# Mixer of a four-layer graph kernel: tokens return behind the gating, the slices that stay are turned last, and the gathering's steps are written out

**Profile.** The page is one execution under the profiler, slowest core; times in us unless marked ns, Lnnn a source line. Parts: engine busy times, 40 slices in busy tenths (PEclk is TensorE's granted clock), DMA queues, the critical chain, the costliest instruction groups (busy, mean ns, idle before and its releaser), DMA issues. The chain is left out here.

```text
span 1123.2 us, 12066 instructions
## 1 busy us (share of the span) xinstructions
PE 1001.8 (89%) x3980; PEld 503.1 (45%) x3980; DVE 776.3 (69%) x1219; ACT 583.9 (52%) x1057; POOL 27.8 (2%) x44
## 2 busy tenths in 40 slices
PE   1788889999789779769999999899999999999996
PEld 1333333444456658624343443344444444445564
DVE  4333344544599662989988899998876699957742
ACT  3434433222589541685555554456656656645564
POOL 0000000000000010100000000000000020000000
PEclk9998999999899997969999999999999999999999
DMA  8999999997343385400000000000000999447884
GB/s 278 418 421 420 419 418 419 420 400 280 132 145 112 126 290 216 160 11 1 1 0 1 1 1 1 1 1 0 1 0 1 328 175 212 140 150 287 298 310 156
DMA packets 75071, 200.76 MB, mean 179 GB/s; under 512 B 7013, under 2 KB 21381, under 8 KB 66566
## 3 DMA queue, kind: packets, MB, share of 16 engines
q1 hardware_dynamic: 69158, 185.63, 43.6%
q0 software_dynamic: 5856, 14.42, 5.8%
HBM read 140.26 MB, written 17.83 MB: 141 GB/s over the span
## 5 line engine op out<-in xcount | busy, mean ns | idle before, releaser
L1775 PE MATMUL late_psum<-att_z,keep_x 128*128 128x512 f32 x1024 | 454.9, 599 | 14.0 <-DVE att_z L1571 9.7
L1542 ACT ACTIVATE att_z<-rows_r_rows,attn_token 128x2048 f32<-128x2048 f32 x127 | 265.8, 2094 | 193.3 <-PE late_psum L1775 193.3
L1571 DVE SCALAR_TENSOR_TENSOR att_z<-att_z,attn_token,masked_mask 128x2048 f32<-128x2048 f32 x127 | 297.2, 2346 | 41.9 <-ACT att_z L1542 40.8
L1775 PEld LDWEIGHTS late_psum<-att_z,keep_x 128*128 128x128 f32 x1024 | 191.3, 191 | 258.4 <-issue 230.1
L484 PE MATMUL gcn_acc<-gcnp_cols,gcnp_y 128*128 128x512 f32 x480 | 217.2, 610 | 42.3 <-DMA gcnp_cols<-in_adjT 40.6
L484 PEld LDWEIGHTS gcn_acc<-gcnp_cols,gcnp_y 128*128 128x128 f32 x480 | 91.7, 195 | 167.2 <-issue 163.1
L361 ACT ACTIVATE gcnp_rows<-gcnp_rows 128x1344 f32<-128x1344 f32 (+7 forms) x56 | 75.8, 1353 | 146.7 <-DMA gcnp_rows<-in_adj 146.2
L427 DVE TENSOR_SCALAR masked_mask<-gcnp_cols 128x2048 uint8<-128x2048 f32 x64 | 77.0, 1220 | 19.5 <-DMA gcnp_cols<-in_adjT 19.5
L1580 DVE TENSOR_SCALAR att_lower<-att_z,attn_token 128x2048 uint8<-128x2048 f32 x64 | 82.2, 1286 | 6.8 <-DVE att_z L1571 0.5
L2018 ACT ACTIVATE mlp_hT<-late_psum,masked_mask 128x64 f32<-128x64 f32 x256 | 56.2, 329 | 36.7 <-PE late_psum L2154 36.3
L2063 DVE COPY mlp_rows<-late_psum 128x256 f32<-128x256 f32 x64 | 27.1, 423 | 46.2 <-PE late_psum L2145 37.7
(11 more groups left out here) (330 smaller groups left out, 872.0 us busy)
## 6 DMA issues: line engine op xcount, KB each, us to landing
gcnp_cols<-in_adjT SPq DMA_DIRECT2D x64, 1024.0 KB, 10.5
mlp_picked<-masked_mask SPq DMA_DIRECT2D x60, 512.0 KB, 3.6
masked_mask<-in_L_ffn_WrT SPq DMA_DIRECT2D x2, 4096.0 KB, 18.6
masked_mask<-masked_mask POOLq DMA_DIRECT2D x2, 4096.0 KB, 39.7
gcnp_rows<-in_adj SPq DMA_DIRECT2D x12, 672.0 KB, 8.6
gcnp_rows<-in_adj SPq DMA_DIRECT2D x8, 928.0 KB, 10.2
gcnp_rows<-in_adj SPq DMA_DIRECT2D x8, 800.0 KB, 10.4
scat_swT<-swT_scratch SPq DMA_DIRECT2D x12, 512.0 KB, 5.0
```

Source lines behind the costliest of these rows:

```text
L1542: nc.scalar.activation(z[:, n % RING, :], core.r_rows[:, half * HALF:(half + 1) * HALF], ACT.Relu, scale=core.token[:, j, LOW:LOW + 1], bi ...
L1571: nc.vector.scalar_tensor_tensor(out=zn, in0=zn, scalar=core.token[:, j, HIGH:HIGH + 1], in1=core.mask[:, j, half * HALF:(half + 1) * HALF ...
L1775: last = nc.tensor.matmul(core.psum[:, ACC_BANKS[p][half][k], :], core.x[:, j, :], z[:, n % RING, k * BANK:(k + 1) * BANK], start=j == 0, ...
```

**Timings so far.**

| | us |
|---|---|
| median of 3 runs | 1128.63 |
| profiled execution | 1125.03 |
| its span | 1123.2 |
| TensorE busy | 1001.8 (89%) |
| VectorE busy | 776.3 (69%) |
| ScalarE busy | 583.9 (52%) |
| GpSimd busy | 27.8 (2%) |

**Computes.**

```python
fx = (x @ W_fx.T + b_fx).reshape(B, N, H, P).transpose(0, 2, 1, 3)
xm = (x @ W_x.T + b_x).reshape(B, N, H, P).transpose(0, 2, 1, 3)
sw = softmax((xm @ W_slice.T + b_slice) / temp, axis=-1)
st = einsum('bhnc,bhng->bhgc', fx, sw) / (sw.sum(2) + 1e-05)[..., None]
ot = _hydra(st, ...)
out = einsum('bhgc,bhng->bhnc', ot, sw)
x = x + out @ out_w.T + out_b

def _hydra(u, ...):
    zxbcdt = u @ in_w.T
    ...
    y = y + x_og * jnp.repeat(x_og @ fcD_w.T + Dp, P, axis=-1)
    yg = y * silu(z)
    yg = yg * rsqrt(mean(square(yg), -1, keepdims=True) + 1e-05) * norm_w
    return yg @ out_w.T
```

**Change tried.** Three things are edited. The 18 steps of the gathering are all written out, with constants in every wait and address. The return of twelve token tiles, issued by GpSimd, moves behind the gating product of `z` and waits for `YGT_READY` (VectorE's scaled copy of the transposed gated result) in addition to `XC_USED`. The four pairs that stay on the chip come last in `PAIR_ORDER` and not third to sixth, with `STAYING`, `STORE_SLOT` and `TURNS` to match: the two transposes that stood ahead of the output projection now follow it.

```diff
-    def steps(eng, step, own=None, per=0):
-
-        for k in range(2):
-            step(k, k)
-        with eng.Fori(0, (pairs - 4) // 4) as i:
-            if own:
-                own.enter(i, 4 * per)
-            for b in range(4):
-                step(4 * i + (b + 2), (b + 2) % 4, True)
-            if own:
-                own.leave((pairs - 4) // 4)
-        for k in range(pairs - 2, pairs + 2):
+    def steps(step):
+
+        for k in range(pairs + 2):
             step(k, k % 4)
...
-            with sp.Fori(0, pairs // 2) as i:
-                for b in range(2):
-                    u = 2 * i + b
-                    sp.wait_ge(sw_ready, u + 3)
-                    sp.dma_start(core.sw_dram[bass.ds(u, 1), :, :].rearrange("a p f -> p (a f)"), sw[:, b, HG:2 * HG]).then_inc(sw_stored[b], 16)
-                    sp.wait_ge(swT_ready, u + 2)
-                    sp.dma_start(core.swT_dram[bass.ds(2 * u, 1), :, :].rearrange("a p f -> p (a f)"), swT[:, b, :]).then_inc(swT_stored[b], 16)
+            for u in range(pairs):
+                b = u % 2
+                sp.wait_ge(sw_ready, u + 3)
+                sp.dma_start(core.sw_dram[u], sw[:, b, HG:2 * HG]).then_inc(sw_stored[b], 16)
+                sp.wait_ge(swT_ready, u + 2)
+                sp.dma_start(core.swT_dram[2 * u], swT[:, b, :]).then_inc(swT_stored[b], 16)
...
-                    ins = nc.vector.tensor_scalar(xn[:, m, q, 1:F], column(core.x, t)[:, 1:F], mean[:, bass.ds(t, 1)],
-                                                  rstd[:, bass.ds(t, 1)], ALU.subtract, ALU.mult)
+                    ins = nc.vector.tensor_scalar(xn[:, m, q, 1:F], core.x[:, t, 1:F], mean[:, t:t + 1],
+                                                  rstd[:, t:t + 1], ALU.subtract, ALU.mult)
...
-PAIR_ORDER = [PAIRS - 2, PAIRS - 1] + list(range(PAIRS - 2))
-
-TURNS = (2, 2, 2, 2, 2, 2, 2, 1, 1, 0)
+PAIR_ORDER = [PAIRS - 2, PAIRS - 1] + list(range(4, PAIRS - 2)) + list(range(4))
+
+TURNS = (2, 2, 2, 2, 2, 2, 2, 0, 2, 0)
...
-STAYING = range(2, 6)
-STORE_SLOT = {i: slot for i, slot in zip([k for k in range(PAIRS) if k not in STAYING], (0, 1, 2, 3, 0, 1, 2, 3, 1, 2, 3, 1))}
+STAYING = range(PAIRS - 4, PAIRS)
+STORE_SLOT = {i: slot for i, slot in zip([k for k in range(PAIRS) if k not in STAYING], (0, 1, 2, 3, 0, 1, 2, 3, 0, 1, 2, 3))}
...
-
-            pool.wait_ge(by_tensor, XC_USED)
-            pool.dma_start(core.x[:, 0:BACK_FIRST, :], core.x_kept[:, 0:BACK_FIRST, :]).then_inc(core.x_back[0], 16)
             pool.wait_ge(by_vector, Z_INVERTED)
             nc.gpsimd.tensor_tensor(z, z, z_e, ALU.mult).then_inc(z_gated, 1)
+
+            pool.wait_ge(by_tensor, XC_USED)
+            pool.wait_ge(by_vector, YGT_READY)
+            pool.dma_start(core.x[:, 0:BACK_FIRST, :], core.x_kept[:, 0:BACK_FIRST, :]).then_inc(core.x_back[0], 16)
```

More of the change, by code:

```diff
@@ L612, in keep_turned, with step @@
                 nc.scalar.activation(swT[:, b, :], turn_ps[:, :], ACT.Copy).then_inc(swT_ready, 1)
-            def step(k, m, inside=False):
-                if inside or k + 1 < pairs:
+            def step(k, m):
+                if k + 1 < pairs:
                     copy_turned(k + 1, (m + 1) % 2)
-                if inside or k < pairs:
+                if k < pairs:
                     exponentials(k, m % 2)
-                if inside or k >= 2:
+                if k >= 2:
                     keep_turned(k - 2, m % 2)
@@ L624, in _ @@
             copy_turned(0, 0)
-            steps(act, step)
+            steps(step)
         @block.vector
@@ L652, in divide, with step @@
                 nc.vector.tensor_tensor(heads(sw[:, b, :]), heads(e[:, b, :]), bcast_mid(inv[:, b, :], G), ALU.mult).then_inc(sw_ready, 1)
-            def step(k, m, inside=False):
-                if inside or k + 1 < pairs:
+            def step(k, m):
+                if k + 1 < pairs:
                     normalise(k + 1, (m + 1) % 4)
-                if inside or k < pairs:
+                if k < pairs:
                     maximum(k, m % 2)
-                if inside or 1 <= k <= pairs:
+                if 1 <= k <= pairs:
                     divide(k - 1, (m + 1) % 2)
@@ L668, in _ @@
             normalise(0, 0)
-            steps(dve, step, own, 3)
+            steps(step)
             dve.wait_ge(gath_done, 1)
@@ L715, in _ @@
             turn(0, 0)
-            steps(pe, step)
+            steps(step)
             nc.tensor.matmul(banks, core.zeros_b[:, 0:P], core.zeros_b[:, :], start=False, stop=True).then_inc(gath_done, 1)
```

**After the run.** New time over old: 0.9952, so close to no change.

The changed kernel takes 1122.99 us (median of 12 runs, 1118.55 to 1129.98) against 1128.65 us before (12 runs, 1125.0 to 1133.94). The ratio is 0.9952, with a 95% interval of 0.9935 to 0.997: faster by about half a per cent, 5.7 us by the medians. The profiled execution took 1120.78 us with a span of 1119.0.

The account below looks back on a forecast made before the run. VectorE was taken to pace the gathering, and TensorE's serial chain of small products to end the mixer. Gains of 2.0 + 3.9 + 3.2 + 1.0 less 1.0 make 9.1 us: 1119.5 us, from 1114 to 1125.

Parts of the forecast that it names:

- the band that was given 0.19: Whole kernel: a time within 0.5% of the kernel before, chance 0.19.
- Gathering, 2.0 us: Gathering on VectorE: constant waits take about 0.17 us off each of twelve loop divisions, 2.0 us in all.
- TensorE's idle time ahead of the projection, 3.9 us: Mixer: TensorE's 3.94 us idle ahead of the output projection goes, as no store or slice stands there; 3.9 us saved.
- The projection at full clock, 3.2 us: Mixer's output projection: its 32 products take 3.7 us at full clock where 6.93 stood; 3.2 us saved.
- 1.0 us for its neighbours: Mixer: other TensorE work at half clock gets faster too, an estimated 1 us saved.
- The price of the early stores, 1.0 us: Mixer: slices 4 to 11 wait for stores to reuse buffers, and copies precede ScalarE's exponentials; 1 us given back.
- the forecast's way to a slower kernel: Mixer: late stores stall ScalarE some 2.7 us in four reuse rounds, about 11 us, near 1135 us; slower, chance 0.05.
- The later return: Tokens' return, sent behind the chain's last gating step: should still land before the first scattered sum needs it.

**Why the forecast held, and which steps of it missed.**

The forecast was 1119.5 us, from 1114 to 1125, as the sum of 2.0 us from the gathering, 3.9 us from a wait of TensorE in the mixer, 3.2 and 1.0 us from TensorE's clock, less 1.0 us for new waits. The kernel took 1122.99 us (1128.65 before, ratio 0.9952, interval 0.9935 to 0.997). The direction and the range held; the clock's terms and the new waits did not, and both made the forecast too large. The chances were too bold: 0.76 for over 0.5% faster, while the measured 0.48% lies in the band that was given 0.19.

At the scatter's start the trace has 5.16 us of gain: 2.41 from the gathering, 4.30 from the wait and 0.87 from the projection, less 2.33 for the later gating and 0.09 behind the projection.

**The main cause.** TensorE no longer stands idle for about 4 us between the mixer's gating and its output projection. Before, it turned a slice there, and had to wait until ScalarE had copied an earlier slice, which itself waited for a store to DRAM. From the gating to the projection's first product 6.02 us passed before and 1.72 us now, 4.3 us less. With the new order of the slices, and the tokens' return left where it was, TensorE also idled only 0.52 us ahead of the projection (1123.88 us, gathering written out). With the tokens' later return and the old order, ScalarE's wait for a store fell from 4.32 to 2.03 us and TensorE's stall from 3.78 to 1.49 us (1122.4 us): the return had crowded the stores. With neither, but the gathering written out, the stall stood as before and the kernel took 1126.74 us. So the order is enough to remove the wait, and the return halves it. Which half carries more of the total time is not shown: counted from the mixer's start to the attention's first product, either one alone gained at most 0.4 us over the kernel with only the gathering written out, and both together 3.6.

**Gathering, 2.0 us: held.** Before, the hardware loop's twelve divisions each idled 0.22 us; with constant waits no idle is listed. The mixer starts 2.41 us earlier, 0.38 of which was there when the slice logits began (300.77 and 300.39); with this part alone it started 2.06 us earlier, with 0.21 of it there at the logits. The time of the whole kernel can't resolve it: 1126.74 against 1127.11 us.

**TensorE's idle time ahead of the projection, 3.9 us: held**, at 4.3 us with the turned slice itself. The forecast had two slices turned there; it was one (four transposes at 420.24 us), and the other stood behind the projection already (427.85).

**The projection at full clock, 3.2 us, and 1.0 us for its neighbours: missed.** The step assumed that the clock would stay up once the long stall was gone. The projection took 6.06 us (6.93 before), 0.9 us less. The stretch from the output products to the scatter was 0.75 us shorter, but the two slices that now stand between the projection and the output products took 1.91 us at half clock where one took 1.06, so nothing was left of that. Only in the scatter's first products, behind the stretch that the forecast counted, did the full clock give 1.66 us (7.41 where 9.07 stood). The clock hung on smaller gaps of TensorE, of 0.3 to 0.8 us between 410 and 416.7 us and perhaps of 2.1 us near 403: with thirteen idle products put into three of these gaps, and nothing else changed, the projection took 3.79 us and the kernel 1119.0 us. In the same products the clock was 0.50 without the filling and 1.00 with it. The Trainium skill, in "TensorE: Matmul & The Clock Gate", section "What's actually happening", says that the array is throttled by default and that activity releases it; this pair of traces agrees. The forecast had the stretch's clock from the trace and asked only which stall would go, not which gaps would stay.

**The price of the early stores, 1.0 us: too small.** Twelve slices pass through four buffers, and a copy to a buffer waits until the buffer's last store has landed. The first store was issued at 391.39 us and the copy that reuses its buffer began at 397.52, 6.1 us later. The Trainium skill, in "DMA: Bandwidth & Descriptors", section "Two DMAs through the same engine are not ordered", names the full completion count as the point at which the data has landed; the kernel's copies wait for that count. ScalarE waited 4.42 and then 1.80 us for stores with the mixer's exponentials behind it in its queue. The first of these cost little, as ScalarE had idled 4.24 us at this place before, for TensorE's transposes; the second is the price. The gating came 2.33 us later in the mixer than before (28.50 against 26.17), and with eight buffers instead of four it was back at 26.41 us. Four stalls of 2.7 us, the forecast's way to a slower kernel, didn't come: the later copies waited 0.5 to 0.9 us for their stores.

With eight buffers the clock stayed up too: the projection took 3.79 us, the scatter started 5.33 us earlier than in the changed kernel, and the kernel took 1118.0 us (ratio 0.992, 0.989 to 0.9949). By the medians that is 9.1 us less than the kernel before on the same chip (1127.11 us). That this is the forecast's own sum is luck: the forecast had taken 1.0 us off for the stores, and the interval reaches from 5.7 to 12.4 us.

**The later return: held.** The forecast said that the tokens, though sent later, would be back before the first scattered sum needs them. That sum followed the scatter's first product by 3.87 us (427.38 to 431.25), and ended its wait with TensorE's products.

What stays open: which of TensorE's gaps cost the clock, in the changed kernel and in that with eight buffers; and why only 3.5 of the latter's 5.33 us are left at the attention's first product. In the scatter both wait for turned weights from DRAM (3.77 and 3.79 us), and the products behind that wait took 6.40 us with eight buffers where 5.29 stood, which is 1.1 us of it.

**What to carry to other kernels.**

When a chain of small products moves, look at what else waits in the same queues: a copy that must wait for a buffer's store delays every exponential behind it in ScalarE's queue, and a ring must span the time from copy to landed store, not only the number of slices in flight. Here that was about 9 us: the first copy ended at 388.48 us, its store was issued at 391.39, behind loads in SP's queue, and the buffer was free by 397.52. No run issued the store sooner. Don't book a stretch's half clock as gained because one stall goes; look at all of TensorE's gaps ahead of it, and if they can't be closed, try to fill them. And where a kernel's total varies by several us through the clock of another stage, read the change at the first instruction of the next stages in the trace, at more than one of them: here a gain at the scatter's start was not yet one at the attention's.

**What the runs showed of the hardware that was not expected.**

Idle work pays: thirteen products of 512 columns on zeros, which take about 3.3 us of TensorE's time by the timeline (1.89 + 0.81 + 0.61), brought 32 products from 6.06 to 3.79 us and the scatter's first product from 40.86 to 37.97 us after the mixer's start. In the changed kernel the clock was at 1.00 from 408 to 416 us, TensorE's gaps were of 0.3 to 0.8 us each between short products, and the clock fell to 0.50 from 418 us on, in the midst of 32 products without a gap. With eight buffers TensorE idled for 1.18 us ahead of 405.85 and for 1.62 us ahead of 410.37, and the clock stayed at 1.00.

In the gathering's hardware loop VectorE idled 0.22 us ahead of each of twelve divisions, which wait for three semaphores with values from registers; written out with constants, no idle was listed. The two things were changed at once, so which of them counts was not taken apart.
